# Attention's summed values and denominators: turned on the chip and divided by VectorE, or sent out as they are and divided later

## The edit

`osb` is no longer turned. After each window SyncE stores it with 5 transfers: the 4 heads' sums go to `AT`, which now has the features in its partitions, and the 4 rows of denominators to DRAM. The small constant is added in ScalarE's copy, as a bias. Once a group's 4 windows are stored, its denominators come back in a layout of 128 partitions, VectorE takes the reciprocals of the group in one instruction, and they go to DRAM; for each pair of groups they come back spread over 16 partitions per head, in two halves of 8 transfers, and GpSimd multiplies `AT` window by window. ScalarE's copy of a window now waits until the window before it is stored. The output projection takes its weights from `AT` directly, without gather, turn and copy; its own weight is loaded in the attention stage.

```diff
+def store_window(sp, m, g, s, pair, w):
+    for h in range(GH):
+        sp.dma_start(m.AT[s * GF + h * DH:s * GF + (h + 1) * DH, ds(pair * SEQ + w * WIN, WIN)],
+                     m.osb[2 * DH * h:2 * DH * h + DH, :]).then_inc(m.osb_stored, 16)
+    sp.dma_start(m.DENS[ds(g, 1), :, w * WIN:(w + 1) * WIN].rearrange("g h t -> (g h) t"), m.osb[DH:P:2 * DH, :])\
+        .then_inc(m.osb_stored, 16)
+def load_dens(sp, m, g):
+    sp.dma_start(m.dens[:, :], m.DENS[ds(g, 1), :, :].rearrange("g h (k x) -> (g h k) x", x=GH * SEQ // P))\
+        .then_inc(m.den_in, 16)
+def load_recips(sp, m, pair, part):
+    half = SEQ // 2
+    for k in range(2 * GH):
+        sp.dma_start(m.rb[k * DH:(k + 1) * DH, :],
+                     m.RECIPS[ds(pair * 2 + k // GH, 1), k % GH:k % GH + 1, part * half:(part + 1) * half]
+                     .rearrange("g h t -> (g h) t").to_broadcast([DH, half])).then_inc(m.rb_in, 16)
+def normalise_window(nc, m, pair, w):
+    rows = m.AT[:, ds(pair * SEQ + w * WIN, WIN)]
+    return nc.gpsimd.tensor_tensor(rows, rows, m.rb[:, w % 2 * WIN:(w % 2 + 1) * WIN], ALU.mult)
 # attend, SyncE
+            def window_in(g, s, pair, w):
+                wait_alone(sp, o_out, raised(g, WINS, w + 1), passed)
+                store_window(sp, m, g, s, pair, w)
-            def step(g, s, nxt, nb=None, nh=None):
+            def step(g, s, nxt, pair, nb=None, nh=None):
+                if not first(g):
+                    window_in(g - 1, 1 - s, pair + (s - 1), WINS - 1)
+                    wait_alone(sp, m.osb_stored, per_group(g, OSB_DMAS * 16 * WINS), passed)
+                    load_dens(sp, m, g - 1)
+                window_in(g, s, pair, 0)
+                if not first(g):
+                    wait_alone(sp, m.rec_done, per_group(g, 1), passed)
+                    store_recips(sp, m, g - 1)
+                    wait_alone(sp, m.rec_stored, per_group(g, 16), passed)
+                    if s == 0:
+                        wait_alone(sp, m.norm_done, per_group(pair - 1, WINS, 1), passed)
+                        load_recips(sp, m, pair - 1, 0)
+                window_in(g, s, pair, 1)
+                if not first(g) and s == 0:
+                    wait_alone(sp, m.norm_done, per_group(pair - 1, WINS, 3), passed)
+                    load_recips(sp, m, pair - 1, 1)
                 max_rows_in(g, s, False)
+                window_in(g, s, pair, 2)
                 if nxt:
                     max_rows_in(g + 1, 1 - s, True)
                 if nb is not None:
                     sp.wait_ge(pv_done, raised(g, NU, NU))
                     load(nb, nh, s, g + 2)
 # attend, ScalarE
-            def window_out(g, w, job):
+            def window_out(g, w):
                 act.wait_ge(pv_done, raised(g, NU, first_unit[w + 1] if w < WINS - 1 else NU))
-                if job is not None:
-                    act.wait_ge(job_ready, job)
-                nc.scalar.activation(osb[:, :], sums[:, :], ACT.Copy).then_inc(o_out, 1)
+                if w or not first(g):
+                    act.wait_ge(m.osb_stored, per_group(g, OSB_DMAS * 16 * WINS, OSB_DMAS * 16 * w))
+                nc.scalar.activation(osb[:, :], sums[:, :], ACT.Identity, bias=m.eps[:, 0:1]).then_inc(o_out, 1)
 # attend, VectorE: normalise() and its jobs are gone
+                    if n == first_unit[1] + BT and not first(g):
+                        wait_alone(dve, m.den_in, per_group(g, 16), passed)
+                        nc.vector.reciprocal(m.recip[:, :], m.dens[:, :]).then_inc(m.rec_done, 1)
 # attend, GpSimd
+                    for part in range(2):
+                        if n == first_unit[2] + part * BT and s == 0 and not first(g):
+                            wait_alone(pool, m.rb_in, per_group(pair, RB_DMAS * 16, RB_DMAS * 8 * (part - 1)), passed)
+                            for q in range(2 * part, 2 * part + 2):
+                                normalise_window(nc, m, pair - 1, q).then_inc(m.norm_done, 1)
 # attend, TensorE: the window jobs are gone
-                for t in range(BT):
-                    last = pe.transpose(bank[number % RING][:, t * P:(t + 1) * P], osb[:, t * P:(t + 1) * P],
-                                        m.ident_f[:, :])
 # output, TensorE (ScalarE's gather and copy and turn() are gone)
+                pe.wait_ge(m.norm_done, WINS * (GROUPS // 2 // BATCH * (b + 1) - 1) + k + 2)
+                if j >= YRING:
+                    pe.wait_ge(x_ready, j - YRING + 1)
                 for t in range(BT):
                     for c in range(KC):
-                        last = pe.matmul(yp[:, j % 2, t, :], at[:, j % 2, c, t * P:(t + 1) * P], wo[:, c, :],
+                        at = (b * KC + c) * SEQ + (k * BT + t) * P
+                        done = pe.matmul(yp[j % YRING][:, t, :], m.AT[:, at:at + P], m.wo[:, c, :],
                                          start=(c == 0), stop=(c == KC - 1))
```

More of the change, by code:

```diff
@@ L75 @@
 EMPTY = 4
+OSB_DMAS = GH + 1
+RB_DMAS = 4 * GH
 FILLS = TILES // EMPTY
@@ L120, in constants @@
     with ExitStack() as st:
-        made, zeroed, ones_made = sems(nc, st, "c_made", "c_zeroed", "c_ones")
+        made, zeroed, ones_made, eps_cut = sems(nc, st, "c_made", "c_zeroed", "c_ones", "c_eps_cut")
         block = st.enter_context(nc.Block())
@@ L139, in _ @@
             nc.vector.memset(m.neghalf[:, :], -0.5).then_inc(ones_made, 1)
+            dve.wait_ge(eps_cut, 2)
+            nc.vector.tensor_reduce(m.eps[:, :], m.eps_by[:, :], AX.X, ALU.add).then_inc(ones_made, 1)
         @block.gpsimd
@@ L146, in _ @@
             nc.gpsimd.memset(m.maskneg[:, :], 0.0).then_inc(made, 1)
-            pool.wait_ge(made, 4)
+            nc.gpsimd.memset(m.eps_by[:, :], DEN_EPS).then_inc(made, 1)
+            pool.wait_ge(made, 5)
             nc.gpsimd.affine_select(out=m.ident_f[:, :], in_=m.ident_f[:, :], compare_op=ALU.not_equal, fill=1.0,
@@ L157, in _ @@
                                     base=WIN - P, pattern=[[-1, WIN]], channel_multiplier=1).then_inc(made, 1)
+            nc.gpsimd.affine_select(out=m.eps_by[:, :], in_=m.eps_by[:, :], compare_op=ALU.is_ge, fill=0.0, base=-DH,
+                                    pattern=[[-2 * DH, GH]], channel_multiplier=1).then_inc(eps_cut, 1)
+            pool.wait_ge(eps_cut, 1)
+            nc.gpsimd.affine_select(out=m.eps_by[:, :], in_=m.eps_by[:, :], compare_op=ALU.is_ge, fill=0.0,
+                                    base=2 * DH - 1, pattern=[[2 * DH, GH]], channel_multiplier=-1).then_inc(eps_cut, 1)
             for e in range(EXPERTS):
@@ L793, in _, with store_recips, attend @@
                 sp.wait_ge(stored[s], BLOCKS // 2 * dmas * 16)
-def attend(nc, m):
+def store_window(sp, m, g, s, pair, w):
[7 more added lines that the diff above has]
+        .then_inc(m.den_in, 16)
+def store_recips(sp, m, g):
+    sp.dma_start(m.RECIPS[ds(g, 1), :, :].rearrange("g h (k x) -> (g h k) x", x=GH * SEQ // P), m.recip[:, :])\
+        .then_inc(m.rec_stored, 16)
+def load_recips(sp, m, pair, part):
[7 more added lines that the diff above has]
+    return nc.gpsimd.tensor_tensor(rows, rows, m.rb[:, w % 2 * WIN:(w % 2 + 1) * WIN], ALU.mult)
+def attend(nc, m, io):
     with ExitStack() as st:
@@ L811, in attend @@
         junk = sb("junk", [P, RING, WIN], BF16)
-        osb = sb("osb", [P, WIN], F32)
-        den = sb("den", [P, 2, BT * GH], F32)
         score = [ps(f"s{h}", [P, 2, WIN]) for h in range(2)]
@@ L818, in attend @@
         (scores_ready, exp_done, pv_done, masked, job_ready, job_read, max_step, rows_ready, rows_stored, rows_early,
-         rows_late, o_out, norm_step, v_in, v_laid, passed) = sems(nc, st, *(f"at_{n}" for n in (
+         rows_late, o_out, v_in, v_laid, passed) = sems(nc, st, *(f"at_{n}" for n in (
              "scores_ready", "exp_done", "pv_done", "masked", "job_ready", "job_read", "max_step", "rows_ready",
-             "rows_stored", "rows_early", "rows_late", "o_out", "norm_step", "v_in", "v_laid", "passed")))
+             "rows_stored", "rows_early", "rows_late", "o_out", "v_in", "v_laid", "passed")))
+        osb = m.osb
         block = st.enter_context(nc.Block())
@@ L846, in attend @@
         jobs[SPLIT_EARLY + 2].insert(2, ("rows", True))
-        for w in range(-1, WINS - 1):
-            jobs[first_unit[w + 1] + 3].append(("window", w))
         PER_GROUP = sum(len(u) for u in jobs)
@@ L855, in listed @@
             for unit in jobs:
-                kept = [j for j in unit if nxt or j[0] in ("own", "window") or j == ("rows", False)]
+                kept = [j for j in unit if nxt or j[0] == "own" or j == ("rows", False)]
                 out.append([(number + k, *j) for k, j in enumerate(kept)])
@@ L894, in groups @@
             body(GROUPS - 1, 1, False)
-        LAST = sum(len(u) for u in listed(False))
         def first(g):
@@ L940, in _ @@
             fill_slots(sp, m, m.XS[1], m.filled[1])
-            step(0, 0, True, 0, 2)
-            step(1, 1, True, 0, 3)
```

(116 more changed lines are left out.)

## The computation

```python
q = x @ Wq.T ; k, v = split(x @ Wkv.T)      # x: (2, 2048, 256), layer-normed; 16 heads of 16 features
q = q * 16 ** -0.5
sim = q k^T, causal
e = exp(sim - max(sim, axis=-1))
num = e @ v
den = sum(e, axis=-1) + 1e-8
out = (num / den)                            # heads side by side again
x = x + out @ Wo.T
```

## The kernel as it stood

| | |
|---|---|
| time, median of 3 | 1267.57 us |
| profiled execution, its own time | 1269.34 us |
| its span | 1267.3 us |
| TensorE matmul busy | 1064.0 us (84%) |
| VectorE busy | 918.0 us (72%) |
| ScalarE busy | 706.8 us (56%) |
| GpSimd busy | 310.8 us (25%) |
| attention stage in the trace | from about 315 us to 1107 us |
| output projection in the trace | from 1107.48 us to 1147.57 us |
| from 700 to 900 us: TensorE, VectorE, ScalarE busy | 191.23, 179.42, 134.98 of 200 us |

### One profiled run, no edit

One profiled execution on the slowest core, in us unless ns is written; L12 is line 12 of the kernel. 1 busy time (PEld: TensorE's weight loads), 2 busy tenths in 40 slices (PEclk: granted clock), 3 DMA queues, 4 the chain that ended last, 5 costly groups with the idle time before them and its releaser, 6 DMA issues. The chain is left out here.

```text
span 1267.3 us, 37534 instructions
## 1 busy us (share of the span) xinstructions
PE 1064.0 (84%) x13912; PEld 539.1 (43%) x13912; DVE 918.0 (72%) x2491; ACT 706.8 (56%) x913; POOL 310.8 (25%) x447
## 2 busy tenths in 40 slices
PE   4455378887989999999899999899999999897374
PEld 2355244443433544544344444344454443384263
DVE  4434448878979999989799999889998992044343
ACT  4443022122656767767567766666776778845352
POOL 3747155222110210210211211111021021112745
PEclk9778689997989999999899999999999999998777
DMA  8853444433230210220120020021012000025252
GB/s 316 289 195 122 132 158 136 163 108 119 80 143 5 73 50 3 61 62 3 43 78 8 24 88 15 8 80 41 5 62 60 3 5 3 4 89 175 96 189 79
DMA packets 82202, 106.90 MB, mean 84 GB/s; under 512 B 23421, under 2 KB 69517, under 8 KB 81736
## 3 DMA queue, kind: packets, MB, share of 16 engines
q1 hardware_dynamic: 73744, 86.26, 21.0%
q0 software_dynamic: 6144, 16.28, 3.7%
q10 hardware_dynamic: 2128, 1.84, 0.5%
HBM read 54.01 MB, written 50.99 MB: 83 GB/s over the span
## 5 line engine op out<-in xcount | busy, mean ns | idle before, releaser
L996 ACT ACTIVATE at_e<-at_s 128x1024 f32<-128x1024 f32 (+3 forms) x640 | 541.0, 896 | 258.7 <-PE at_s L1192 252.3
L572 DVE TENSOR_REDUCE pm<-at_b 128x1 f32<-128x512 f32 x714 | 468.1, 685 | 50.4 <-PE at_b L561 49.2
L561 PE MATMUL at_b<-k,q 96*32 96x512 bf16 (+3 forms) x4704 | 387.2, 356 | 18.1 <-DVE pm L572 7.3
L1192 PE MATMUL at_s<-q,k 99*32 99x512 bf16 (+3 forms) x5120 | 353.5, 351 | 16.1 <-issue 7.1
L1155 PE MATMUL at_o<-at_e,v 128*32 128x512 f32 (+3 forms) x2560 | 300.5, 533 | 3.2 <-POOL at_e L969 2.9
L561 PEld LDWEIGHTS at_b<-k,q 96*32 96x32 bf16 x4704 | 129.9, 95 | 270.4 <-DVE pm L572 124.4
L573 DVE CUSTOM_DVE_ANT_0 at_junk<-at_b,maskneg 128x128 bf16<-128x128 f32 (+1 forms) x462 | 220.7, 485 | 20.4 <-PE at_b L561 17.1
L969 POOL TENSOR_SCALAR_AFFINE_SELECT at_e<-at_e 128x256 f32<-128x256 f32 x256 | 102.8, 409 | 516.8 <-ACT at_e L996 514.0
L1192 PEld LDWEIGHTS at_s<-q,k 99*32 99x32 bf16 x5120 | 133.9, 97 | 125.9 <-ACT at_e L996 31.1
L1155 PEld LDWEIGHTS at_o<-at_e,v 128*32 128x32 f32 x2560 | 82.2, 111 | 44.4 <-POOL at_e L969 6.6
L389 POOL DMA_INDIRECT slots<-X,f_slot x64 | 62.8, 982 | 45.4 <-DVE f_slot L346 18.5
(11 more groups left out here) (120 smaller groups left out, 862.7 us busy)
## 6 DMA issues: line engine op xcount, KB each, us to landing
slots<-empty SPq DMA_DIRECT2D x16, 520.0 KB, 8.8
f_xe<-slots SPq DMA_DIRECT2D x14, 520.0 KB, 8.5
q_parts<-pr_parts SPq DMA_DIRECT2D x8, 768.0 KB, 5.0
k_parts<-pr_parts SPq DMA_DIRECT2D x8, 768.0 KB, 3.9
q<-q_parts SPq DMA_DIRECT2D x32, 192.0 KB
k<-k_parts SPq DMA_DIRECT2D x32, 192.0 KB
sum<-X SPq DMA_DIRECT2D x1, 4096.0 KB, 18.1
f_we<-w_t SPq DMA_DIRECT2D x2, 2048.0 KB, 17.8
```

The source lines that it names most:

```text
L561: last = pe.matmul(bank[q:q + cols, 0:width], m.Q[s][0:ROWS, w, h, t % BT * P + q:t % BT * P + q + cols], m.K[s][0:ROWS, c, h, 0:width], s ...
L572: return nc.vector.tensor_reduce(out, bank[:, 0:width], AX.X, ALU.max)
L996: nc.scalar.activation(ex[n % ERING][:, 2 * half:2 * half + 2, off:WIN], score[half][:, :, off:WIN], ACT.Exp).then_inc(exp_done, 1)
L1192: last = pe.matmul(score[half][k:k + COLS, h, off:WIN], K[s][:, kb // BT, hh, key:key + COLS], Q[s][:, w, hh, off:WIN], start=True, stop=True)
```

## Measured

The edit cost 21.2% of the run time.

The change made the kernel slower by a fifth: 1533.15 us (median of 4 runs, 1532.43 to 1539.09) against 1266.07 us before, a ratio of 1.2121 with a 95% interval of 1.2082 to 1.216. The span of the profiled execution, the slowest of the four, went from 1267.3 to 1537.3 us.

A forecast was written before the change was run, and what follows sets the result against it. TensorE was taken to set attention's pace, with the change's added cost in SyncE's queue: 1267.6 - 35 (saving) + 246 (six stops) + 17 (first group) + 10 (clock) = 1506 us; predicted 1505 us, range 1425 to 1545.

The forecast's parts named there:

- The main cause: Attention, group starts: window 3's store lands 52 us after the first of 25 loads, stopping ScalarE and TensorE; slower, chance 0.95.
- contention on the DMA engines: Follow-up's alternative: loads fill shared DMA engines, so stores on ScalarE's queue stay late; 1310 to 1500 us; no chance given.
- The stop of each group: Attention, window 0's copy in six groups with loads: waits for the previous window 3's store, 41 us each, 246 us.
- The stop of the first group: Attention, first group: first loads and the filling of the slots precede window 0's store in SyncE's queue, some 17 us more.
- The saving: TensorE's path: 21.0 us of turns in attention, 9.9 us in the output projection, gather and copy about 4; about 35 us.
- The lower clock after a stop: TensorE after the long stops: a lower clock may add about 10 us in all.
- The other side, the stores landing in 2 us: Attention: stores do not wait behind loads, so only the saving stays, 1233 us; chance of faster by over 0.3%: 0.04.

## Afterwards

### Why the prediction was right, and where its terms were off

**The main cause.** Forecast was a slower kernel, 1505 us (1425 to 1545), because the store of a group's last window stands behind 25 loads in SyncE's queue and the one buffer that it empties is needed again some 11 us later. Measured was 1533.15 us, and the trace has that stop: 294.4 us of ScalarE's waits for stores, passed on to TensorE. Two runs show that it needs both the queue's order and the one buffer. With the stores on ScalarE's queue, beside the same loads, the waits fell to 13.7 us and the kernel took 1255.73 us. With four buffers, and the store as late in SyncE's queue as ever, it took 1247.66 us. A third shows that it is not this store alone: with it put ahead of the loads, and nothing else moved, the kernel still took 1507.23 us, since VectorE then waited 237.7 us for the read-back of the denominators, the next transfer behind the loads. So the order and the single buffer together cost about 1533.15 - 1247.66 = 285.5 us, and the rest of the change is worth about 18 us; the run with four buffers also moved some steps of SyncE, VectorE and GpSimd, and what those are worth by themselves was not measured.

**The rival, contention on the DMA engines.** It would have kept the stores late on any queue. With the stores on ScalarE's queue all five of a window had landed, and the next copy begun, 10.3 us after the copy, while SyncE's loads ran. The Trainium skill, page "DMA: Bandwidth & Descriptors", section "Queues, rings and completion order", says that each DMA engine takes turns between the queues it has work for, a packet at a time; that run agrees, with a wait of 2.25 us beside the loads where SyncE's queue gave 44.46. The same page of the Trainium skill, section "Rules for kernel authors", says of spreading transfers over issuing engines for bandwidth that it saves only the issue time; no run here speaks against that, but for a small transfer that somebody waits for the place in the queue was worth some 41 us in each of six groups (261.4 us of waits against 13.7).

**The stop of each group, forecast at 41 us, measured at 41.8 to 45.5 us.** The landing was right: forecast 52 us after the first load, measured some 52 (586.00 to 638.40). The next use of the buffer was put 10.8 us after window 3's copy, from one group of the trace before. That group was not typical: just before, TensorE had been busy for 1.64 of 5 us, and in the next 5 us its granted clock was 0.61. Windows of that stretch of the kernel before (us, busy time of each engine, granted clock, DMA share, GB/s):

```profile
610.00:615.00 5.00, 1.64 (x44) 0.76 (x36) 2.32 (x7) 0.87 (x3) 1.41 (x4) 1.00 0.05 11
615.00:620.00 5.00, 4.22 (x56) 2.00 (x60) 2.42 (x5) 2.65 (x4) 0.82 (x2) 0.61 0.06 11
```

In the five other groups with loads the copies of the kernel before were 8.0 us apart four times and 9.9 once, and after the change the sums of window 0 were ready 7.25 us after window 3's copy. So the buffer was needed some 3.5 us sooner than forecast in this group, and the six stops come to 261.4 us where 246 were forecast.

**The stop of the first group, forecast at 17 us, measured at 33.1 us.** Here the queue holds loads, the filling of the slots and the output weights ahead of the first store. The term was mis-sized by a reading, which the prediction does not spell out: a copy of the trace before at 335.14 was taken for window 0's and window 1's put 18 us later. It was window 1's itself; window 0's is at 317.11:

```profile
317.11 0.60 ACT L983 ACTIVATE at_osb<-at_o 128x512 f32<-128x512 f32 x1
...
335.14 0.60 ACT L983 ACTIVATE at_osb<-at_o 128x512 f32<-128x512 f32 x1
```

After the change window 1 was ready at 337.7 and its copy came at 370.78. The two terms together are 31.5 us more than forecast, and the whole forecast was low by 28: what the other two terms below missed almost cancels.

**The saving, forecast at 35 us.** The output stage gave 9.3 us less; the turns of 9.9 us and the first gather and copy, some 4, went, but the second half of the stage now waits for GpSimd's products (2.6 us of TensorE's idle time); the other 2 us were not traced. In attention the 21.0 us of turns did not come back in full where four buffers take the stops away: the stretch from the first to the last copy of a window went from 787.74 to 774.55 us, 13.2 us less. There GpSimd is late instead. It works in program order, and its copy of the values stands ahead of masks that TensorE's sums need; the copy waits for the last of the 25 loads:

```profile
767.06 1.04 POOL L1021 COPY v<-at_vr 128x1024 f32<-128x1024 f32 x1 [29.52 <-DMA at_vr<-values]
768.51 2.28 PE L1197 MATMUL at_o<-at_e,v 128*32 128x512 f32 x8 [4.15 <-POOL at_e L1040]
```

In three groups of that run TensorE waited so for 2.45 to 4.15 us, and from window 1's copy to window 2's it took 34.0, 36.8 and 38.2 us, where 31.1 us passed in a group without the wait: some 16 us in all. In the kernel after, whose stops let the values land first, those stretches took 31.0 to 31.5 us in all six groups. There attention without its stops is 17.6 us shorter than before, although the slower work behind the stops takes about 15 us (next paragraph), so an estimate of the saving in that kernel is 33 us in attention and 9.3 in the output stage, 42 us rather than 35.

**The lower clock after a stop, forecast at 10 us.** Windows of one stop of the kernel after (columns as above):

```profile
455.00:495.00 40.00, 0.00 (x0) 0.00 (x0) 0.00 (x0) 0.10 (x1) 0.00 (x0) 0.50 0.24 75
495.00:505.00 10.00, 9.36 (x96) 3.46 (x100) 4.91 (x10) 6.30 (x7) 0.00 (x0) 0.66 0.09 20
505.00:546.00 41.00, 39.26 (x695) 17.92 (x684) 37.38 (x114) 27.75 (x36) 7.39 (x17) 1.00 0.03 7
```

TensorE did nothing for 40 us, and its granted clock stood at 0.50, the lower of its two levels (1.2 of 2.4 GHz). In the 10 us behind the stop the mean was 0.66, then full. From window 0's copy to window 1's it took 20.20 us after such a stop (638.40 to 658.60) and 17.22 us with four buffers (626.49 to 643.71). Over the six stops the difference was 2.0 to 3.1 us each, 15 us in all, not 10. It does not show in a group as a whole, since the waits for GpSimd fell away: without its stop a group took 97.6 to 103.0 us, against 96.8 to 107.4 us with four buffers.

**The other side, the stores landing in 2 us.** That would have needed a queue that is empty at that moment. With the stores on the other queue the kernel took 1255.73 us, 0.8% less than before, so the side on which the time ends hung on the queue's order, with one buffer behind it.

### What to carry to other kernels

Before a small transfer is put into a chain that engines wait for, read in the trace what its queue is doing at that moment: in this kernel a transfer was as late as all that its queue had been given ahead of it, so that a window of 136 KB was stored 52 us after the loads began. Moving one such transfer ahead of the bulk is not enough; follow every one that somebody waits for, or give them a queue of their own, or buffers enough to cover the delay. And read the interval that sets the slack in more than one group, since a single one can lie behind a pause.

### What the runs showed of the hardware

In the group that starts at 586.00 SyncE's queue took the first nine loads at 0.6 to 0.8 us each and the later ones at 1.5 to 2.2 us each. What followed them was held at issue: four small stores took 14.47 us, and a single read-back 12.29 us (with the store put ahead of the loads). In such a stretch the loads moved 75 GB/s at a DMA share of 0.24. SyncE's issues follow one another without a pause there, so whatever its program has behind them, a wait included, comes that much later. ScalarE's queue, with only small stores on it, took 0.54 to 0.74 us for an issue in the same stretch (1.27 us at most in the whole run), and the exponentials ran on: their mean was 894 ns against 895.

Beside the loads a read-back of 32 KB on ScalarE's queue took 5.6 to 6.5 us from issue to landing, and 3.0 us in the group without loads.
